# Score and mask products of two attentions, issued as four products of 32 weight columns each

## The chip, the cores and the metric

The kernel runs on one core of a Trainium2 chip. The metric is the device time of one execution in microseconds (us); lower is better. TensorE (PE in the rows) multiplies matrices: weights are loaded into its array of 128 by 128 cells (PEld rows, LDWEIGHTS), then a moving operand streams past them (PE rows, MATMUL) and the result lands in PSUM. VectorE is DVE, ScalarE is ACT, GpSimd is POOL, and SyncE (SP) issues most transfers.

## The reference

Input: 2 sequences of 1024 tokens, 128 features. Two attention layers of 16 heads of 8 features each, the first one causal with rotary positions and a low-rank addition to the q and v weights, the second one without a mask; each is followed by a projection, a residual and layer norms. Then a mixture of 8 experts (hidden size 512, one expert per token).

```python
scores = jnp.einsum('bhqd,bhkd->bhqk', q, k) / jnp.sqrt(jnp.float32(dh))
scores = jnp.where(causal[None, None], jnp.float32(-1000000000.0), scores)   # first attention only
attn = jax.nn.softmax(scores, axis=-1)
out = jnp.einsum('bhqk,bhkd->bhqd', attn, v)
...
x = _layernorm(x + _L0_attn_ref(x, ...), axis=-1)
x = x + _msa(_layernorm(x, ln1_w, ln1_b), w_qkv, w_proj)
x = x + _moe_mlp(_layernorm(x, ln2_w, ln2_b), gate_w, gate_b, w1, w2)
```

## The kernel before

Both attentions are made by the same function, `attention`, called once with `causal=True` and once with `causal=False`. Four heads (`HG`) are treated together; 2 sequences times 4 groups of heads give 8 iterations (`NIT`). q and k are held as stacks of bf16 parts (`qs`, `ks`), so that one product of bf16 operands with 96 or 128 rows gives a score of nearly float32 precision.

Every score is computed twice. First `scores_for_max` (L740) makes a block of 128 queries by up to 512 keys in one of three banks of PSUM (`ring`, printed as `mx`); VectorE takes the row maximum of it (L887), and the maxima are turned (L789), split on GpSimd and sent back into three rows of `qs`. Then `scores` (L753) makes blocks of 128 keys by up to 512 queries with the maximum already subtracted, into `st`; ScalarE takes the exponential of two heads at once (L870) into `probs`, in float32. `values` (L770) multiplies the probabilities of four heads with the values of one block of keys: four products of 32 weight columns, each into its own 32 partitions of the bank `po`, and summed there over the blocks of keys. When a chunk of 512 queries is done, ScalarE copies `po` to `osb` (L861), TensorE turns it with four transposes (L781), and VectorE divides by the sums (L910, L913).

In the causal attention, blocks on the diagonal get the mask by a further product of 128 columns, a bf16 identity times a block of mask values, added into the same bank (L743 for `mx`, L756 for `st`).

An iteration is a list of steps (a chunk of queries and a block of keys): 12 in the causal attention, 16 in the other, so 96 and 128 steps in all. The order in a step is written out by hand: unit 0, the scores of pair 0, unit 1, the scores of pair 1, unit 2, the values of the step before, unit 3, where a unit is one call of `scores_for_max` and a pair is two heads. The units run 14 steps ahead of the scores, possibly in the next iteration. These first 14 steps of units (56 units in each attention) are issued on their own before the loop, in what is called the opening below. TensorE waits for `ring_read` before a unit and for `exp_done` before scores and values; these waits are made by the engine's own queue, in order. The iterations are a loop of two passes over three unrolled iterations, followed by the last two.

The operands of a product decide how TensorE treats it. A product whose weights fill 128 columns uses the whole array. The products of L770 have 32 weight columns and an output that starts at partition 0, 32, 64 or 96: each uses one group of 32 columns of the array. A float32 product of the program appears as two records of the trace (two loads and two products), a bf16 one as one of each.

Of the kernel before, what the change touches and what calls it, by code (L numbers as in the profile page):

```python
# [25 lines left out]
P = 128  # L26
# [10 lines left out]
MROW = 96  # L37
CH = 512
NCH = T // CH
QPC = CH // P  # L40
KB = T // P
VW = 32
# [441 lines left out]
def attention(nc, ctx, block, m, name, causal, projected, sem):  # L484
# [51 lines left out]
    st = [m["st"][:, 2 * CH * s:2 * CH * (s + 1)].rearrange("p (j q) -> p j q", j=2) for s in range(2)]  # L536
    ring = [m["mx"][:, CH * s:CH * (s + 1)] for s in range(RING)]
    po = m["po"]
    qs, ks, vst = m["qs"], m["ks"], m["vst"]
# [38 lines left out]
    def run_steps(engine, step):  # L578

        def body(it, slot, loads):  # L580
            for h in range(CARRY, NS):
                step(it, slot, h, loads)
            if has(it, 1):
                for h in range(CARRY):
                    step(it + 1, (slot + 1) % SLOTS, h, lambda ahead: loads(ahead + 1))

        for h in range(CARRY):
            step(0, 0, h, lambda ahead: ahead // SLOTS + 1)
        run(engine, body)

    def is_int(it, n):
        return isinstance(it, int) and it == n

    def has(it, ahead):
        return not (isinstance(it, int) and it + ahead >= NIT)

    def unit_of(h, k):

        v = h + LEAD
        return v // NS, per * (v % NS) + k  # L600
# [16 lines left out]
    def position(it, slot, e):  # L617

        n = number[e] + FIRST - (missing[it, e] if isinstance(it, int) and it >= NIT - 2 else 0)
        if is_int(it, 0) and n < FIRST + number[TURN_1, "turn_1", 0]:  # L620
            n += 1
        return it * NR + n, (slot * NR + n) % RING

    def last_place():
        n = NIT * NR + FIRST - lacking
        return n, n % RING
# [10 lines left out]
    def emit(some, steps_too):  # L637
# [94 lines left out]
        @block.tensor  # L732
        def _(pe):
            def scores_for_max(slot, u, place):
                j, qb, ck, w = units[u]
                r, bank = place

                pe.wait_ge(ring_read, r + 1)
                diagonal = causal and (qb + 1) * P == ck * CH + w
                mm = nc.tensor.matmul(ring[bank][:, 0:w], qs[0:MROW, slot, qb // QPC, j, qb % QPC * P:qb % QPC * P + P],  # L740
                                      ks[0:MROW, slot, j, ck * CH:ck * CH + w], start=True, stop=not diagonal)
                if diagonal:
                    mm = nc.tensor.matmul(ring[bank][:, w - P:w], m["identb"][:], m["mask_qk"][:], start=False, stop=True)  # L743
                mm.then_inc(ring_ready, 1)

            def scores(it, slot, h, pair):
                qc, kb, q0, w = steps[h]

                pe.wait_ge(exp_done, 2 * NS * it + (2 * h + pair + 1))
                diagonal = causal and kb * P >= qc * CH  # L750
                for jj in range(2):
                    j = 2 * pair + jj
                    mm = nc.tensor.matmul(st[pair][:, jj, 0:w], ks[:, slot, j, kb * P:kb * P + P],  # L753
                                          qs[:, slot, qc, j, q0:CH], start=True, stop=not diagonal)
                    if diagonal:
                        mm = nc.tensor.matmul(st[pair][:, jj, 0:P], m["identb"][:], m["mask_kq"][:], start=False, stop=True)  # L756
                mm.then_inc(st_ready, 1)

            def values(it, slot, h):
                qc, kb, q0, w = steps[h]  # L760
                if h == 0:

                    pe.wait_ge(v_staged, it + 1)
                if kb == 0:

                    pe.wait_ge(o_out, NCH * it + (qc + 1))

                pe.wait_ge(exp_done, 2 * NS * it + (2 * h + 4))
                for j in range(HG):
                    mm = nc.tensor.matmul(po[VW * j:VW * j + VW, q0:CH], vst[:, slot, kb, j, :],  # L770
                                          probs[:, (2 * h + j // 2) % PROBS, j % 2, 0:w],
                                          start=(kb == 0), stop=(h == chunk_end[qc]))
                mm.then_inc(pv_done, 1)

            def turn_outputs(it, qc, place):
                r, bank = place

                pe.wait_ge(o_out, NCH * it + (qc + 2))
                pe.wait_ge(ring_read, r + 1)
                for i in range(CH // P):  # L780
                    mm = nc.tensor.transpose(ring[bank][:, P * i:P * i + P], osb[:, qc, P * i:P * i + P], m["ident"][:])  # L781
                mm.then_inc(ring_ready, 1)

            def turn_maxima(it, slot, c, place):
                r, bank = place

                pe.wait_ge(negmax_ready, NCH * it + (c + 1))
                pe.wait_ge(ring_read, r + 1)
                nc.tensor.transpose(ring[bank][0:HG * QPC, 0:P], negmax[:, slot, c, :], m["ident"][:]  # L789
                                    ).then_inc(ring_ready, 1)  # L790

            if causal and 0 in some:

                pe.wait_ge(projected["v_copied"], B * NCH)
            for r in some:
                it, u, c = opening[r]
                if u == 0:

                    pe.wait_ge(stacks_in[it], STACK_IN)
                if u is None:  # L800
                    turn_maxima(it, it, c, (r, r % RING))
                else:
                    scores_for_max(it, u, (r, r % RING))
            if not steps_too:
                return


            pe.sem_inc(pv_done, 4)

            pe.wait_ge(projected["rest1"], 2 * B * NCH)  # L810
            pe.wait_ge(projected["v_copied"], B * NCH)

            def step(it, slot, h, loads):
                def unit(k):
                    ahead, u = unit_of(h, k)
                    if has(it, ahead):
                        if u == 0:

                            pe.wait_ge(stacks_in[(slot + ahead) % SLOTS], loads(ahead) * STACK_IN)
                        scores_for_max((slot + ahead) % SLOTS, u, position(it, slot, (h, "unit", k)))  # L820

                qc = steps[h][0]
                if h == 0 or h == chunk_end[qc - 1] + 1:

                    pe.wait_ge(mrows_in[qc], M_IN * it + M_IN)
                unit(0)
                scores(it, slot, h, 0)
                unit(1)
                scores(it, slot, h, 1)
                unit(2)  # L830
                if h > 0:
                    values(it, slot, h - 1)
                elif not is_int(it, 0):
                    values(it - 1, (slot - 1) % SLOTS, NS - 1)
                unit(3)
                if h == TURN_1 and not is_int(it, 0):
                    turn_outputs(it - 1, NCH - 1, position(it, slot, (h, "turn_1", 0)))
                if h == TURN_0:
                    turn_outputs(it, 0, position(it, slot, (h, "turn_0", 0)))
                for c, (at, ahead) in enumerate(TURN_M):  # L840
                    if h == at and has(it, ahead):
                        turn_maxima(it + ahead, (slot + ahead) % SLOTS, c, position(it, slot, (h, "turn_m", c)))

            run_steps(pe, step)
            values(NIT - 1, (NIT - 1) % SLOTS, NS - 1)
            turn_outputs(NIT - 1, NCH - 1, last_place())
# [692 lines left out]
```

## Time and profile before

| | |
|---|---|
| median of 3 runs | 912.57 us (912.2 to 916.52) |
| profiled execution, its time | 916.29 us |
| profiled execution, its span (first to last instruction) | 914.5 us |
| first attention, after its opening | 108 to 350 us of the span |
| second attention, after its opening | 430 to 790 us |
| PE busy, DVE busy, ACT busy | 792.7, 650.4, 471.5 us |

A busy TensorE in these rows is an engine with at least one product under way; the end of a product is modelled, so its own duration (0.38 us for 512 columns of bf16) is longer than the distance at which the next one starts. The starts are what sets the pace, and the rows of a timeline have them. Successive records of one line are merged into one row, with their count; a row at the edge of a queried stretch counts only the records that reach into it.

### The profile page before, as it was taken

Reading aid. Unit: us, or ns where it says so; the run is one execution under the profiler, and the core shown is the slowest. Engines: PE = TensorE matmul, PEld = TensorE weight load, DVE = VectorE, ACT = ScalarE, POOL = GpSimd, SP = SyncE. Lnnn points to the kernel's source line nnn. Section 1 sums busy time; section 2 is a strip of 40 time slices with the busy share of each in tenths; the row PEclk is TensorE's granted clock in tenths of the full one; section 3 lists DMA queues with packets and bytes.
Section 4 is the critical chain, followed back from the end, with each engine's and each line's share of the span. In section 5 each row is a group of like instructions: output and inputs, shape, how many; then the busy total and the mean of one; then the engine's idle time right before and its main releaser. Section 6 shows DMA issues by size and latency. Waiting matters only on the chain. (4 is left out here: it accounts for less than half of the span.)

```text
span 914.5 us, 16033 instructions
## 1 busy us (share of the span) xinstructions
PE 792.7 (87%) x4958; PEld 331.2 (36%) x4959; DVE 650.4 (71%) x1364; ACT 471.5 (52%) x588; POOL 190.3 (21%) x338
## 2 busy tenths in 40 slices
PE   4739999979999995579999999899999999970795
PEld 2313444434444434312233333233333332260684
DVE  3939887857887607479888888788888885061364
ACT  1400656536565672401666666566666667820442
POOL 7311121021021103500101010101010101046387
PEclk9955999989999997855999999999999999975798
DMA  4250220120210000430101010010101000462231
GB/s 107 79 149 14 55 44 14 52 55 2 54 50 7 1 2 9 133 109 2 45 10 41 14 39 16 14 42 4 51 1 53 2 1 2 133 184 81 74 90 29
DMA packets 29455, 42.65 MB, mean 47 GB/s; under 512 B 6775, under 2 KB 22280, under 8 KB 28224
## 3 DMA queue, kind: packets, MB, share of 16 engines
q1 hardware_dynamic: 27168, 37.21, 14.9%
q0 software_dynamic: 1600, 3.36, 1.1%
q10 hardware_dynamic: 608, 1.07, 0.5%
q8 instruction: 46, 0.75, 0.3%
q14 instruction: 33, 0.27, 0.1%
HBM read 28.74 MB, written 12.93 MB: 46 GB/s over the span
## 5 line engine op out<-in xcount | busy, mean ns | idle before, releaser
L887 DVE TENSOR_REDUCE a_maxima<-mx 128x1 f32<-128x512 f32 (+3 forms) x896 | 514.3, 628 | 109.2 <-PE mx L743 53.0
L870 ACT ACTIVATE a_probs<-st 128x1024 f32<-128x1024 f32 x448 | 394.4, 931 | 296.0 <-PE st L753 184.9
L740 PE MATMUL mx<-ks,qs 96*128 96x512 bf16 (+3 forms) x896 | 322.8, 389 | 39.2 <-issue 26.0
L753 PE MATMUL st<-qs,ks 128*128 128x512 bf16 (+3 forms) x896 | 254.2, 360 | 1.7 <-ACT a_probs L870 1.5
L770 PE MATMUL po<-a_probs,vst 128*32 128x512 f32 (+3 forms) x1792 | 219.4, 562 | 0.6 <-ACT a_probs L870 0.6
L740 PEld LDWEIGHTS mx<-ks,qs 96*128 96x128 bf16 x896 | 81.9, 99 | 292.7 <-DVE a_maxima L887 207.3
L699 POOL TENSOR_TENSOR a_mparts<-a_mrows,a_zeros 16x128 bf16<-16x128 f32 x32 | 14.2, 444 | 572.1 <-DVEq L903 572.1
L753 PEld LDWEIGHTS st<-qs,ks 128*128 128x128 bf16 x896 | 84.9, 99 | 85.8 <-ACT a_probs L870 21.5
L770 PEld LDWEIGHTS po<-a_probs,vst 128*32 128x32 f32 x1792 | 35.3, 108 | 83.0 <-issue 72.6
L743 PE MATMUL mx<-mask_qk,identb 128*128 128x128 bf16 x256 | 58.1, 237 | 0.0
L756 PE MATMUL st<-mask_kq,identb 128*128 128x128 bf16 x256 | 50.8, 221 | 0.0
L910 DVE RECIPROCAL a_sums<-mx 128x16 f32<-128x16 f32 x32 | 8.1, 254 | 53.0 <-PE mx L781 52.8
L1463 DVE COPY moe_w<-w 128x512 f32 x23 | 11.0, 479 | 35.6 <-PE st L1307 31.9
L1323 ACT ACTIVATE moe_xs<-st,a_lb,a_lw 128x128 f32<-128x128 f32 x23 | 10.5, 458 | 43.5 <-PE st L1281 43.5
L1281 PE MATMUL st<-ident,moe_taken 128*128 128x128 f32 x23 | 6.9, 298 | 28.0 <-DMA moe_taken<-slots 28.0
L1307 PE MATMUL st<-moe_xs,moe_w 128*128 128x128 f32 x184 | 27.1, 293 | 1.5 <-ACT moe_xs L1323 0.6
L743 PEld LDWEIGHTS mx<-mask_qk,identb 128*128 128x128 bf16 x256 | 26.5, 103 | 2.9 <-issue 0.3
L756 PEld LDWEIGHTS st<-mask_kq,identb 128*128 128x128 bf16 x256 | 25.2, 98 | 3.5 <-issue 0.2
L468 POOL TENSOR_TENSOR a_probs<-a_rest,a_probs 128x512 bf16<-128x512 f32 x16 | 18.3, 1154 | 36.4 <-ACT a_probs L442 36.4
L1289 PE MATMUL mx<-w,moe_hidden 128*128 x184 | 25.0, 279 | 0.8 <-DVE moe_total L1470 0.6
L1307 PEld LDWEIGHTS st<-moe_xs,moe_w 128*128 128x128 f32 x184 | 23.6, 201 | 4.8 <-issue 3.3
L1388 POOL DMA_INDIRECT out<-moe_y,moe_taken x23 | 23.5, 1024 | 5.7 <-issue 5.7
(159 smaller groups left out, 538.3 us busy)
## 6 DMA issues: line engine op xcount, KB each, us to landing
qs<-parts_q SPq DMA_DIRECT2D x48, 192.0 KB
ks<-parts_k SPq DMA_DIRECT2D x48, 192.0 KB
w<-in_L_ffn_w SPq DMA_DIRECT2D x8, 512.0 KB, 7.6
parts_q<-a_probs SPq DMA_DIRECT2D x12, 256.0 KB, 4.4
parts_k<-a_probs SPq DMA_DIRECT2D x12, 256.0 KB, 4.6
slots<-no_token SPq DMA_DIRECT2D x1, 2955.5 KB, 12.2
moe_taken<-slots SPq DMA_DIRECT2D x23, 128.5 KB, 2.1
qs<-a_mparts SPq DMA_DIRECT2D x96, 4.0 KB, 1.7
```

Source lines behind the costliest of these rows:

```text
L468: nc.gpsimd.tensor_tensor(parts[:, which, 2, cols], rest[:, n % 2, :], parts[:, which, 1, cols], ALU.subtract).then_inc(part3, 1)
L699: nc.gpsimd.tensor_tensor(mparts[:, slot, c, 0, :], src, zeros[:], ALU.add).then_inc(m_split, 1)
L740: mm = nc.tensor.matmul(ring[bank][:, 0:w], qs[0:MROW, slot, qb // QPC, j, qb % QPC * P:qb % QPC * P + P], ks[0:MROW, slot, j, ck * CH:ck ...
L743: mm = nc.tensor.matmul(ring[bank][:, w - P:w], m["identb"][:], m["mask_qk"][:], start=False, stop=True)
L753: mm = nc.tensor.matmul(st[pair][:, jj, 0:w], ks[:, slot, j, kb * P:kb * P + P], qs[:, slot, qc, j, q0:CH], start=True, stop=not diagonal)
L756: mm = nc.tensor.matmul(st[pair][:, jj, 0:P], m["identb"][:], m["mask_kq"][:], start=False, stop=True)
L770: mm = nc.tensor.matmul(po[VW * j:VW * j + VW, q0:CH], vst[:, slot, kb, j, :], probs[:, (2 * h + j // 2) % PROBS, j % 2, 0:w], start=(kb = ...
L870: nc.scalar.activation(probs[:, (2 * h + pair) % PROBS, :, 0:w], st[pair][:, :, 0:w], ACT.Exp).then_inc(exp_done, 1)
L887: nc.vector.tensor_reduce(maxima[:, slot, qb // QPC, QPC * j + qb % QPC, ck:ck + 1], ring[bank][:, 0:w], X, ALU.max).then_inc(ring_read, 1)
L1289: mm = nc.tensor.matmul(mx[:, CH * slot:CH * slot + P], hidden[:, slot, c, :], w["w2"][:, bass.ds(e, 1), c, :].rearrange("p o d -> p (o d) ...
L1307: mm = nc.tensor.matmul(st[:, CH * slot + P * c:CH * slot + P * c + P], w1[:, slot, P * c:P * c + P], xs[:, slot, :], start=True, stop=True)
L1388: nc.gpsimd.indirect_dma_start(out=to, out_offset=bass.IndirectOffsetOnAxis(taken[:, k, ROW - 1:ROW].bitcast(I32), 0), in_=y[:, k, :], in_ ...
```

## The change

Each product of `scores_for_max` and `scores`, and each mask product, becomes four: the same moving operand, 32 of the 128 weight columns, and the 32 partitions of the output that belong to them. All operands, results, semaphores and waits stay what they were; the wait stands before the first of the four, the signal behind the last. `VW` is 32 and `P` is 128.

```diff
                 diagonal = causal and (qb + 1) * P == ck * CH + w
-                mm = nc.tensor.matmul(ring[bank][:, 0:w], qs[0:MROW, slot, qb // QPC, j, qb % QPC * P:qb % QPC * P + P],
-                                      ks[0:MROW, slot, j, ck * CH:ck * CH + w], start=True, stop=not diagonal)
-                if diagonal:
-                    mm = nc.tensor.matmul(ring[bank][:, w - P:w], m["identb"][:], m["mask_qk"][:], start=False, stop=True)
+                for c in range(0, P, VW):
+                    q = qb % QPC * P + c
+                    mm = nc.tensor.matmul(ring[bank][c:c + VW, 0:w], qs[0:MROW, slot, qb // QPC, j, q:q + VW],
+                                          ks[0:MROW, slot, j, ck * CH:ck * CH + w], start=True, stop=not diagonal)
+                for c in range(0, P, VW) if diagonal else ():
+                    mm = nc.tensor.matmul(ring[bank][c:c + VW, w - P:w], m["identb"][:, c:c + VW], m["mask_qk"][:],
+                                          start=False, stop=True)
                 mm.then_inc(ring_ready, 1)
...
-                    mm = nc.tensor.matmul(st[pair][:, jj, 0:w], ks[:, slot, j, kb * P:kb * P + P],
-                                          qs[:, slot, qc, j, q0:CH], start=True, stop=not diagonal)
-                    if diagonal:
-                        mm = nc.tensor.matmul(st[pair][:, jj, 0:P], m["identb"][:], m["mask_kq"][:], start=False, stop=True)
+                    for c in range(0, P, VW):
+                        mm = nc.tensor.matmul(st[pair][c:c + VW, jj, 0:w], ks[:, slot, j, kb * P + c:kb * P + c + VW],
+                                              qs[:, slot, qc, j, q0:CH], start=True, stop=not diagonal)
+                    for c in range(0, P, VW) if diagonal else ():
+                        mm = nc.tensor.matmul(st[pair][c:c + VW, jj, 0:P], m["identb"][:, c:c + VW], m["mask_kq"][:],
+                                              start=False, stop=True)
                 mm.then_inc(st_ready, 1)
```

The order on TensorE around a values block (L770) and the transposes of the outputs (L781) in the second attention. Before (the size is output partitions by columns; REGISTER_ALU rows compute a number to wait for):

```order
L740 MATMUL mx<-ks,qs 128x512
L770 MATMUL po<-a_probs,vst 32x512 x4
L738 REGISTER_ALU
L740 MATMUL mx<-ks,qs 128x512
L778 REGISTER_ALU
L779 REGISTER_ALU
L781 MATMUL mx<-ident,a_osb 128x128 x4
L738 REGISTER_ALU
L740 MATMUL mx<-ks,qs 128x512
L749 REGISTER_ALU
L753 MATMUL st<-qs,ks 128x512 x2
```

The same place on TensorE in the changed kernel, where L742 and L757 are the two score products, L775 the values and L786 the transposes:

```order
L742 MATMUL mx<-ks,qs 32x512 x4
L775 MATMUL po<-a_probs,vst 32x512 x4
L738 REGISTER_ALU
L742 MATMUL mx<-ks,qs 32x512 x4
L783 REGISTER_ALU
L784 REGISTER_ALU
L786 MATMUL mx<-ident,a_osb 128x128 x4
L738 REGISTER_ALU
L742 MATMUL mx<-ks,qs 32x512 x4
L752 REGISTER_ALU
L757 MATMUL st<-qs,ks 32x512 x8
```

The order of the work is the same. Before, the values block was the only work in column groups and stood between products of the whole array; now the transposes are the only work of the whole array and stand between products in column groups.

On TensorE in a diagonal step of the first attention, before:

```order
L749 REGISTER_ALU
L753 MATMUL st<-qs,ks 128x384
L756 MATMUL st<-mask_kq,identb 128x128
L753 MATMUL st<-qs,ks 128x384
L756 MATMUL st<-mask_kq,identb 128x128
L738 REGISTER_ALU
L740 MATMUL mx<-ks,qs 128x384
L743 MATMUL mx<-mask_qk,identb 128x128
```

and in the changed kernel (L760 and L745 are the mask products):

```order
L752 REGISTER_ALU
L757 MATMUL st<-qs,ks 32x384 x4
L760 MATMUL st<-mask_kq,identb 32x128 x4
L757 MATMUL st<-qs,ks 32x384 x4
L760 MATMUL st<-mask_kq,identb 32x128 x4
L738 REGISTER_ALU
L742 MATMUL mx<-ks,qs 32x384 x4
L745 MATMUL mx<-mask_qk,identb 32x128 x4
```

A score product and its mask product each become a round of four, and the mask's round follows the score's in the same four column groups.

## Rows read from the trace of the kernel before

**Rows 1.** The page: TensorE's busy time over the whole span.

```profile
PE 792.7 (87%) x4958; PEld 331.2 (36%) x4959; DVE 650.4 (71%) x1364; ACT 471.5 (52%) x588; POOL 190.3 (21%) x338
```

**Rows 2.** Busy time by stretch: both attentions after their openings, and the second's opening.

```profile
core 0: us, PE busy (x) PEld busy (x) DVE busy (x) ACT busy (x) POOL busy (x), PEclk, DMA share, GB/s
...
108.00:350.00 242.00, 231.73 (x1926) 106.13 (x1925) 167.16 (x371) 143.66 (x197) 31.02 (x74) 0.99 0.11 28
...
430.00:790.00 360.00, 356.50 (x2010) 109.35 (x2008) 296.27 (x514) 247.16 (x263) 35.21 (x84) 0.99 0.11 30
...
392.00:430.00 38.00, 35.94 (x64) 6.87 (x65) 35.33 (x60) 1.02 (x1) 2.16 (x5) 0.50 0.16 53
```

**Rows 3.** Groups of TensorE's products: out<-in, shapes, count, busy us, mean ns.

```profile
L740 PE MATMUL mx<-ks,qs 96*128 96x512 bf16 (+3 forms) x896 | 322.8, 389 | 39.2 <-issue 26.0 <-DMA ks<-parts_k 8.9 <-DVE a_maxima L887 2.8
L753 PE MATMUL st<-qs,ks 128*128 128x512 bf16 (+3 forms) x896 | 254.2, 360 | 1.7 <-ACT a_probs L870 1.5
L770 PE MATMUL po<-a_probs,vst 128*32 128x512 f32 (+3 forms) x1792 | 219.4, 562 | 0.6 <-ACT a_probs L870 0.6
...
L743 PE MATMUL mx<-mask_qk,identb 128*128 128x128 bf16 x256 | 58.1, 237 | 0.0
L756 PE MATMUL st<-mask_kq,identb 128*128 128x128 bf16 x256 | 50.8, 221 | 0.0
...
L781 PE MATMUL mx<-ident,a_osb 128*128 128x128 f32 x128 | 19.6, 275 | 1.4 <-ACT a_osb L861 1.4
...
L789 PE MATMUL mx<-ident,a_negmax 128*16 128x128 f32 x32 | 9.4, 292 | 0.1
```

**Rows 4.** Timeline of TensorE over one step of the second attention: start, duration.

```profile
502.60 0.38 PE L740 MATMUL mx<-ks,qs 96*128 96x512 bf16 x1
...
502.91 1.06 PE L770 MATMUL po<-a_probs,vst 128*32 128x512 f32 x8
...
503.36 0.61 PE L770 MATMUL po<-a_probs,vst 128*32 128x512 f32 x4
503.91 0.60 PE L740 MATMUL mx<-ks,qs 96*128 96x512 bf16 x2
...
505.44 0.38 PE L740 MATMUL mx<-ks,qs 96*128 96x512 bf16 x1
505.74 0.64 PE L770 MATMUL po<-a_probs,vst 128*32 128x512 f32 x4
```

**Rows 5.** Timeline of TensorE in the first attention, where products are narrow.

```profile
132.55 0.42 PE L770 MATMUL po<-a_probs,vst 128*32 128x128 f32 x8
132.90 0.28 PE L740 MATMUL mx<-ks,qs 96*128 96x256 bf16 x1
...
340.48 0.22 PE L753 MATMUL st<-qs,ks 128*128 128x128 bf16 x1
...
340.75 0.22 PE L756 MATMUL st<-mask_kq,identb 128*128 128x128 bf16 x1
```

**Rows 6.** Timeline: a values block while the granted clock was 0.50.

```profile
583.17 1.07 PE L770 MATMUL po<-a_probs,vst 128*32 128x512 f32 x2
...
584.03 1.08 PE L770 MATMUL po<-a_probs,vst 128*32 128x512 f32 x4
```

**Rows 7.** Timeline around a turn of the maxima, in the second attention.

```profile
533.56 0.39 PE L740 MATMUL mx<-ks,qs 96*128 96x512 bf16 x1
533.79 0.27 PE L789 MATMUL mx<-ident,a_negmax 128*16 128x128 f32 x1
```

**Rows 8.** Weight loads: two groups (mean ns of one), and one block's in the timeline.

```profile
L770 PEld LDWEIGHTS po<-a_probs,vst 128*32 128x32 f32 x1792 | 35.3, 108 | 83.0 <-issue 72.6 <-ACT a_probs L870 5.5 <-ACT a_osb L861 3.4
...
L1307 PEld LDWEIGHTS st<-moe_xs,moe_w 128*128 128x128 f32 x184 | 23.6, 201 | 4.8 <-issue 3.3 <-ACT moe_xs L1323 0.8
...
502.91 0.16 PEld L770 LDWEIGHTS po<-a_probs,vst 128*32 128x32 f32 x8 [0.42 <-issue]
```

**Rows 9.** The page's queue that carries instructions, and TensorE's densest microsecond (columns as Rows 2).

```profile
q8 instruction: 46, 0.75, 0.3%
...
340.70:341.70 1.00, 1.00 (x21) 0.41 (x18) 0.00 (x0) 0.66 (x2) 0.00 (x0) 1.00 0.00 0
```

## The prediction

> **What bounds the kernel now.** I read the page first: PE is busy 87% of the span [rows 1]. Then the stretches: in the two attentions after their openings PE is busy 231.73 of 242 us and 356.50 of 360 us, at a granted clock of 0.99, while DVE has 296.27 and ACT 247.16 us of work in the 360 [rows 2]. These 602 us are bound by TensorE; in the second attention 64 us of slack stand between it and the next engine. The opening of the second attention is another matter: the clock is 0.50, and DVE is busy 35.33 of 38 us, so the row maxima set its pace. What follows the attentions does not contain the changed lines.
>
> Busy time does not tell the pace of TensorE, since product ends are modelled; starts do. In a plain step of the second attention [rows 4] the values block starts at 502.91, its second pass at 503.36, the first product of the whole array at 503.91, the eighth at 505.44 and the next values block at 505.74. From this I read three things.
>
> A product of the whole array with 512 columns takes (505.44 − 503.91)/7 = 0.219 us. With 128 columns, five starts lie between 340.48 and 340.75 [rows 5], so 0.054 us each. The difference is 0.165/384 = 0.43 ns for a column, about one cycle of 2.4 GHz (0.417), so 512 columns stream for 0.213 us and the rest, 0.005 us or less, is what one product costs on top.
>
> Work in four column groups is truly parallel: eight float32 records of two passes each are done in 1.00 us; one after another they would stream for 8 × 2 × 0.213 = 3.4 us.
>
> Going over from the whole array to groups, and back, costs time. The last product before the block starts 0.31 us ahead of it (502.60 to 502.91) instead of 0.213, so 0.10 us are lost. The two passes have a period of 0.45 us, so the block should last 0.91 and lasts 1.00: 0.09 us lost on the way back. Together 0.19 us a block. The Trainium skill, page "TensorEngine Tiling", section Key Properties, says that changing the tiling mode drains TensorE; by that rule, the trace agrees, with 0.19 us for the pair.
>
> **The change part by part.**
>
> (a) Changes of mode removed. There are 1792/8 = 224 values blocks [rows 3], and around each the products are now in column groups too: 224 × 0.19 = −42.6 us.
>
> (b) Every whole product becomes a round of four. Its price depends on what a round costs beyond its streaming. The nearest rows are the values' rounds at full clock: 0.45 us for 2 × 512 columns [rows 4], so 0.45 − 0.427 = 0.026 us on top. The narrow block has two rounds of 2 × 128 columns and one way back in 0.35 us [rows 5]: (0.35 − 0.09)/2 = 0.13, less 0.107, leaves 0.023 us. So it is a constant of some 0.026 us a round, whatever the width, against 0.004 us for a whole product. The other bound is the values block at the clock of 1.2 GHz: 583.17 to 584.03 is 0.86 us [rows 6], and 2 × 512 columns at 1.2 GHz stream for 0.853, so there a round costs under 0.01 us on top. The ends are therefore 0.003 and 0.026 us; I take 0.026, since the attentions run at 0.99 of the clock, as do the rows that show it, though these rows are float32 and no row has a bf16 product in column groups. Outside the openings there are 1792 − 112 = 1680 score products and about 512 − 40 = 472 mask products [rows 3]. At +0.022 us each, 2152 rounds make +47.3 us.
>
> (c) Changes of mode added. The transposes stay on the whole array. There are 128/4 = 32 groups of L781 and 32 of L789 [rows 3], three of the latter in openings. Today L740 is followed by a transpose after 0.23 us [rows 7], hardly more than a plain product, so nothing is paid there. Now each such group stands between column groups: about 60 × 0.18 = +10.8 us (0.19 less what is paid today).
>
> (d) Waits. The wait stands before the first of four, so the other three queue behind it, as does everything later on TensorE, as before. The signal comes with the last of four, which starts some 0.02 us after the first (eight loads of 0.108 us are done in 0.16 us [rows 8], so starts in column groups are (0.16 − 0.108)/7 = 0.007 us apart). VectorE reads three banks deep and has slack, so this costs nothing; if that cover were gone, it would be 0.02 us a unit, 17 us in all. ACT's few waits in diagonal steps swallow some of what PE loses there, some 1 us.
>
> (e) Openings. VectorE is the bound [rows 2] and hides a longer round: nothing; without that cover 112 × 0.03 = 3 us.
>
> (f) Issue. A plain step has 16 + 16 = 32 loads and products now and 80 after, 28 a microsecond. The densest microsecond today has 21 + 18 = 39 records [rows 9]. The instruction queue moved 46 packets in 0.3% of 16 engines' span, 0.95 us each [rows 9]; if all were TensorE's, the 9917 records growing by 3 × 2304 × 2 = 13824 would make 110 of them, one in 6 to 8 us. Covered by the queue's running ahead, so nothing; a stall of 1 us for each new packet would be 60 us.
>
> The sum: −42.6 + 47.3 + 10.8 − 1 = +14.5, say +15 us. Against the profiled execution that is 916.3 + 15 = 931.3. That execution is 3.7 us above the median of 912.57, so I forecast 912.6 + 15 = 927.5 us, with 920 to 940 for this case alone.
>
> The sum breaks even where a round costs (42.6 + 1 − 10.8)/2152 = 0.015 us more than a whole product, that is 0.019 us on top of its streaming. This one number decides the sign.
>
> **The rivals.**
>
> *Rounds as tight as whole products* (on the other side). The mechanism: the next load for a column group is fully hidden behind the product under way in it, so a bf16 round starts at 0.216 to 0.22 us distance. For it: the slow-clock block shows no such cost [rows 6], and bf16 operands are half as wide as float32 ones. Against it: both widths at full clock show it [rows 4, 5]. Then (b) is about 0 and the sum is −42.6 + 10.8 = −32: 881 us, range 876 to 893. VectorE would be busy 296 of about 341 us, so it doesn't take over. It decides below 0.019 us a round. Chance 0.27.
>
> *Something in between.* A round costs only the stagger of its four starts. The rows put that at 0.02 us (d), so the sum is near zero: 893 to 920, chance 0.13. The Trainium skill, page "TensorE: Matmul & The Clock Gate", section Measured speedup vs the span model, gives a pack of tiles the duration of one product plus about 4 ns for each further tile. By that rule a round would be 12 ns on top, an estimate of 2152 × 0.008 = +17 in place of +47, and 898 us; the trace's stagger is larger than that.
>
> *Narrow rounds bound by their loads.* A load of 32 columns takes 108 ns and one of 128 float32 columns 201 [rows 8], so 96 columns more take about 93 ns and 32 columns some 27 to 31. If the four loads of a round go one after another, a round can't be shorter than about 0.11 us, against the 0.08 that (b) gives a mask. With some 600 rounds of 128 columns that is +18 us more: 945 us, range 940 to 960. Against it: eight loads of a values block are done within 0.16 us [rows 8]. The Trainium skill, "TensorEngine Tiling", section Restrictions, says that column tiling disables the fast weight load, which speaks for this rival; wide rounds of 0.24 us hide it in either case. Chance 0.13.
>
> *Larger costs*: instructions that arrive late as in (f), or a clock that drops to 1.2 GHz although PE works on, as in the opening [rows 2]. 970 us and more; nothing in the attentions' rows speaks for it. Chance 0.05. That leaves 0.42 for the forecast.
>
> **How the numbers follow.** The likeliest case gives 927.5. The range is 878 to 948: it takes in the two bounds of the round's cost and the body of the load rival, and leaves out the edge of the tight case, the upper half of the load rival and the larger costs. About 0.5% (4.6 us) is what a measurement of this kernel can tell from no change. Faster: 0.27 and most of the case in between, 0.35. Same: 0.06. Slower: 0.59.
>
> **What would show it.** In the profile after, a plain step of the second attention should have: values block to next round 0.91 instead of 1.00 us, last round to values block 0.24 instead of 0.31, and rounds of 512 columns at 0.24 instead of 0.219, so the step stays at 2.83 us. A mask round should take 0.08 us. Around each transpose group 0.1 us should be lost on either side. The first attention should be longer by about 10 us, the second by about 4. I am wrong if bf16 rounds follow at under 0.23 us, if they are over 0.25, or if the clock in the attentions falls below 0.99.

## The result

The changed kernel takes 887.04 us (median of 4 runs, 885.44 to 890.6) against 912.93 us for the kernel before (now over 4 runs): a ratio of 0.970, interval 0.968 to 0.973. It is 26 us faster; 15 us slower was forecast, with 878 to 948 as the range and 0.35 as the chance of faster. The measured time lies in the range, on the other side of zero; it is within the rival "rounds as tight as whole products" (876 to 893).

The profiled execution took 888.27 us, its span is 886.4. First the page of the changed kernel, then its stretches (both end earlier than in [rows 2], and the second begins earlier), and the groups that answer to [rows 3].

```profile
PE 756.7 (85%) x11870; PEld 379.7 (43%) x11871; DVE 647.9 (73%) x1364; ACT 470.8 (53%) x588; POOL 190.9 (22%) x338
...
q8 instruction: 101, 1.65, 0.8%
```

```profile
108.00:340.00 232.00, 217.25 (x5165) 118.82 (x5158) 162.49 (x355) 141.62 (x196) 30.61 (x72) 0.99 0.12 30
...
420.00:770.00 350.00, 343.40 (x4975) 143.78 (x4971) 296.76 (x519) 255.08 (x271) 35.43 (x84) 0.98 0.12 32
```

```profile
L742 PE MATMUL mx<-ks,qs 96*32 96x512 bf16 (+3 forms) x3584 | 333.4, 387 | 39.1 <-issue 26.4 <-DMA ks<-parts_k 8.6 <-DVE a_maxima L892 3.2
L757 PE MATMUL st<-qs,ks 128*32 128x512 bf16 (+3 forms) x3584 | 261.9, 361 | 3.2 <-ACT a_probs L875 2.7
L775 PE MATMUL po<-a_probs,vst 128*32 128x512 f32 (+3 forms) x1792 | 214.9, 549 | 4.4 <-issue 3.7
```

Busy time says little: the two score groups are even a little busier than before, although the kernel is faster. The starts tell it. This is the changed kernel's timeline for one step of the second attention, at the place of [rows 4]; a row x4 is one round, x8 two.

```profile
502.14 0.39 PE L742 MATMUL mx<-ks,qs 96*32 96x512 bf16 x4
502.36 1.03 PE L775 MATMUL po<-a_probs,vst 128*32 128x512 f32 x8
...
502.79 0.60 PE L775 MATMUL po<-a_probs,vst 128*32 128x512 f32 x4
...
503.22 0.60 PE L742 MATMUL mx<-ks,qs 96*32 96x512 bf16 x8
...
504.74 0.39 PE L742 MATMUL mx<-ks,qs 96*32 96x512 bf16 x4
504.96 0.60 PE L775 MATMUL po<-a_probs,vst 128*32 128x512 f32 x4
```

Eight rounds of 512 columns start between 503.22 and 504.96, so 0.218 us each: the pace of whole products. The last round is followed by the values block after 0.22 us instead of 0.31, and the block lasts 0.86 us instead of 1.00. The step takes 2.60 us instead of 2.84. Also the two float32 passes of the values, which the change does not touch, are now 0.43 us apart instead of 0.45.

The transposes pay for it, as forecast. Around a turn of the maxima (compare [rows 7]), in the second attention of the changed kernel:

```profile
519.50 0.39 PE L742 MATMUL mx<-ks,qs 96*32 96x512 bf16 x4
519.83 0.28 PE L794 MATMUL mx<-ident,a_negmax 128*16 128x128 f32 x1
520.03 0.40 PE L742 MATMUL mx<-ks,qs 96*32 96x512 bf16 x4
```

The turn comes 0.33 us after the round instead of 0.23, and the next product 0.20 us after the turn. Before, that product followed the turn of [rows 7] after 0.11 us:

```profile
533.90 0.38 PE L740 MATMUL mx<-ks,qs 96*128 96x512 bf16 x1
```

From the first exponential of an attention to the first one of its last step, the first attention takes 243.4 us instead of 250.5, the second 345.5 instead of 367.0; the openings, from their first product to the first of `scores`, are as they were (28.2 and 28.5 us, 34.2 and 34.2). So the second gained 21.5 us and the first only 7.1. The timeline of the first shows where a part went: after the jump back to the loop's second pass, TensorE now waits twice for instructions.

```profile
190.85 0.66 PE L786 MATMUL mx<-ident,a_osb 128*128 128x128 f32 x4
194.85 0.40 PE L742 MATMUL mx<-ks,qs 96*32 96x512 bf16 x4 [3.35 <-issue]
...
195.96 0.60 PE L775 MATMUL po<-a_probs,vst 128*32 128x256 f32 x4
199.56 0.41 PE L775 MATMUL po<-a_probs,vst 128*32 128x256 f32 x2 [3.00 <-issue]
```

### The profile page after: what moved, and what is told of

Same layout as the page of the kernel before. It is cut to its first block and busy times, and to the rows that moved or that the text cites. A ratio compares the mean times of both kernels' runs of the same rounds, so it can differ in the third digit from the quotient of the medians.

```text
span 886.4 us, 29857 instructions
## 1 busy us (share of the span) xinstructions
PE 756.7 (85%) x11870; PEld 379.7 (43%) x11871; DVE 647.9 (73%) x1364; ACT 470.8 (53%) x588; POOL 190.9 (22%) x338
## 5 line engine op out<-in xcount | busy, mean ns | idle before, releaser
L742 PE MATMUL mx<-ks,qs 96*32 96x512 bf16 (+3 forms) x3584 | 333.4, 387 | 39.1 <-issue 26.4
L757 PE MATMUL st<-qs,ks 128*32 128x512 bf16 (+3 forms) x3584 | 261.9, 361 | 3.2 <-ACT a_probs L875 2.7
L775 PE MATMUL po<-a_probs,vst 128*32 128x512 f32 (+3 forms) x1792 | 214.9, 549 | 4.4 <-issue 3.7
L742 PEld LDWEIGHTS mx<-ks,qs 96*32 96x32 bf16 x3584 | 99.9, 97 | 222.1 <-DVE a_maxima L892 103.6
L757 PEld LDWEIGHTS st<-qs,ks 128*32 128x32 bf16 x3584 | 95.8, 97 | 80.0 <-ACT a_probs L875 22.4
L775 PEld LDWEIGHTS po<-a_probs,vst 128*32 128x32 f32 x1792 | 53.8, 111 | 43.2 <-issue 5.7
L745 PE MATMUL mx<-mask_qk,identb 128*32 128x128 bf16 x1024 | 62.6, 236 | 1.0 <-issue 1.0
L760 PE MATMUL st<-mask_kq,identb 128*32 128x128 bf16 x1024 | 52.7, 220 | 0.0
L745 PEld LDWEIGHTS mx<-mask_qk,identb 128*32 128x32 bf16 x1024 | 30.1, 102 | 19.3 <-issue 16.7
L760 PEld LDWEIGHTS st<-mask_kq,identb 128*32 128x32 bf16 x1024 | 28.1, 97 | 3.5 <-issue 0.5
```

The lines of the kernel that those rows point to most:

```text
L742: mm = nc.tensor.matmul(ring[bank][c:c + VW, 0:w], qs[0:MROW, slot, qb // QPC, j, q:q + VW], ks[0:MROW, slot, j, ck * CH:ck * CH + w], sta ...
L745: mm = nc.tensor.matmul(ring[bank][c:c + VW, w - P:w], m["identb"][:, c:c + VW], m["mask_qk"][:], start=False, stop=True)
L757: mm = nc.tensor.matmul(st[pair][c:c + VW, jj, 0:w], ks[:, slot, j, kb * P + c:kb * P + c + VW], qs[:, slot, qc, j, q0:CH], start=True, st ...
L760: mm = nc.tensor.matmul(st[pair][c:c + VW, jj, 0:P], m["identb"][:, c:c + VW], m["mask_kq"][:], start=False, stop=True)
```

## The experiments

A change of mode is here TensorE's going over from products of one width of column group to another, the whole array being one such width. The theory at this point: the gain is all changes of mode that are gone, and a round costs no more than a whole product once the mode is set. The rival: products in groups are cheaper by themselves. Each kernel was timed beside the kernel before, which took 914.57 us beside the first four.

**Only `scores` in column groups.** The kernel before, with the second half of the change alone (its masks too); `scores_for_max` stays on the whole array.

```diff
-                    mm = nc.tensor.matmul(st[pair][:, jj, 0:w], ks[:, slot, j, kb * P:kb * P + P],
-                                          qs[:, slot, qc, j, q0:CH], start=True, stop=not diagonal)
+                    for c in range(0, P, VW):
+                        mm = nc.tensor.matmul(st[pair][c:c + VW, jj, 0:w], ks[:, slot, j, kb * P + c:kb * P + c + VW],
+                                              qs[:, slot, qc, j, q0:CH], start=True, stop=not diagonal)
...
```

> Only the products of `scores` and their masks are issued in column groups; those of `scores_for_max` stay on the whole array. A step then changes mode three times and back (scores, scores, values) instead of once. If the gain of the full change came from changes of mode that are gone (the theory), this loses 2 x about 0.2 us in each TensorE-bound step, a plain step of the second attention goes from 2.84 to 3.2 us, and the time is 970 to 1005 us. If products in column groups are cheaper by themselves (the rival), half of the change brings half of its gain: 895 to 905 us. Either way the first round after a change of mode should be followed at 0.227 us, and the next at 0.218.

Measured: 991.7 us, ratio 1.084 (1.081 to 1.088). The timeline of this kernel, second attention:

```profile
601.33 0.38 PE L740 MATMUL mx<-ks,qs 96*128 96x512 bf16 x1
601.64 0.61 PE L754 MATMUL st<-qs,ks 128*32 128x512 bf16 x8
602.19 0.39 PE L740 MATMUL mx<-ks,qs 96*128 96x512 bf16 x1
602.51 0.62 PE L754 MATMUL st<-qs,ks 128*32 128x512 bf16 x8
```

Each entry into groups takes 0.31 or 0.32 us instead of 0.22, and each pair of rounds 0.55 until the next whole product instead of 0.44. A plain step is 3.27 us, 0.43 more than before for two more pairs: 0.22 us a pair. Half of the change makes the kernel 77 us slower, where the rival wanted 895 to 905 us; the rival is out. Within a pair of rounds the second starts 0.228 us after the first, 0.010 more than in the steady state, with starts in neighbouring groups 3.5 ns apart.

**Only `scores_for_max` in column groups.** The first half of the change alone (its masks too).

```diff
+                for c in range(0, P, VW):
+                    q = qb % QPC * P + c
+                    mm = nc.tensor.matmul(ring[bank][c:c + VW, 0:w], qs[0:MROW, slot, qb // QPC, j, q:q + VW],
+                                          ks[0:MROW, slot, j, ck * CH:ck * CH + w], start=True, stop=not diagonal)
...
```

> Only the products of `scores_for_max` and their masks are issued in column groups; those of `scores` stay on the whole array. A step changes mode twice and back instead of once. Theory (changes of mode): one more pair of 0.2 us a step, a plain step of 3.0 us, 930 to 960 us. Rival (groups are cheaper by themselves): 895 to 905 us.

Measured: 956.97 us, ratio 1.047 (1.043 to 1.050); a plain step takes 3.03 us, 0.19 more than before, for one more pair. In this kernel's timeline the values block again stands between rounds, not between whole products:

```profile
600.29 0.40 PE L742 MATMUL mx<-ks,qs 96*32 96x512 bf16 x4
600.51 1.03 PE L773 MATMUL po<-a_probs,vst 128*32 128x512 f32 x8
601.37 0.61 PE L742 MATMUL mx<-ks,qs 96*32 96x512 bf16 x8
602.14 0.38 PE L756 MATMUL st<-qs,ks 128*128 128x512 bf16 x1 [0.16 <-issue]
```

It is entered after 0.22 us and lasts 0.86, as in the full change, in a kernel that is slower than before. The price hangs on the neighbours.

**Two groups of 64 columns in place of four of 32.** From the changed kernel, with `GC` for `VW` in both functions; `values` stays at 32.

```diff
+GC = 64
...
-                for c in range(0, P, VW):
+                for c in range(0, P, GC):
                     q = qb % QPC * P + c
-                    mm = nc.tensor.matmul(ring[bank][c:c + VW, 0:w], qs[0:MROW, slot, qb // QPC, j, q:q + VW],
+                    mm = nc.tensor.matmul(ring[bank][c:c + GC, 0:w], qs[0:MROW, slot, qb // QPC, j, q:q + GC],
...
```

> The changed kernel with two products of 64 weight columns in place of four of 32; the values stay at 32. Theory, in the form that any change of group size drains the array: the drains around each values block are back, a plain step of the second attention takes 2.84 us and the time is that of before, 905 to 915 us. In the form that only going to and from the whole array drains: a plain step of 2.60 us and 884 to 890 us.

Measured: 926.48 us, ratio 1.013 (1.010 to 1.016). The plain step takes 2.85 us, 0.01 more than before: the first form of the theory holds, and a change of group size costs as much as one to the whole array. The time is outside the 905 to 915 expected. I had left out that the turns of outputs and maxima now lie between two changes as well; at 60 × 0.18 = 11 us they would account for it. The timeline of this kernel around a values block:

```profile
600.43 0.38 PE L743 MATMUL mx<-ks,qs 96*64 96x512 bf16 x2
600.74 1.07 PE L776 MATMUL po<-a_probs,vst 128*32 128x512 f32 x8
...
601.73 0.62 PE L743 MATMUL mx<-ks,qs 96*64 96x512 bf16 x4
```

0.31 us into the block, 0.99 until the next round: the numbers of [rows 4]. The Trainium skill, page "TensorEngine Tiling", section Key Properties, says that changing the mode, and not just the tile, drains TensorE; by that rule, the trace agrees for 64 against 32 columns too.

**Turns in column groups as well.**

```diff
                 for i in range(CH // P):
-                    mm = nc.tensor.transpose(ring[bank][:, P * i:P * i + P], osb[:, qc, P * i:P * i + P], m["ident"][:])
+                    for c in range(0, P, VW):
+                        mm = nc.tensor.matmul(ring[bank][c:c + VW, P * i:P * i + P],
+                                              osb[:, qc, P * i + c:P * i + c + VW], m["ident"][:], start=True, stop=True)
...
-                nc.tensor.transpose(ring[bank][0:HG * QPC, 0:P], negmax[:, slot, c, :], m["ident"][:]
-                                    ).then_inc(ring_ready, 1)
+                nc.tensor.matmul(ring[bank][0:HG * QPC, 0:P], negmax[:, slot, c, :], m["ident"][:],
+                                 start=True, stop=True).then_inc(ring_ready, 1)
```

> The changed kernel, with the turns of outputs and maxima also in column groups, as float32 products with the identity instead of transposes. Theory: the 0.1 us before and after each of the 64 groups of turns is gone (13 us in all), and in exchange the turns stream twice as long (4 x 0.21 instead of 4 x 0.11 us for outputs, 0.21 instead of 0.11 us for maxima), some 17 us in all: 885 to 895 us, with no distance over 0.23 us between the round before a turn and the turn. Rival (the 0.31 us before a turn is not a drain but belongs to the turn itself): the distance stays at 0.31 us and the time is 900 us or more.

Measured: 889.9 us, ratio 0.973 (0.969 to 0.977), no difference from the change that can be told. A turn of the outputs in this kernel:

```profile
517.03 0.41 PE L742 MATMUL mx<-ks,qs 96*32 96x512 bf16 x4
517.25 1.07 PE L787 MATMUL mx<-ident,a_osb 128*32 128x128 f32 x32
518.13 0.42 PE L742 MATMUL mx<-ks,qs 96*32 96x512 bf16 x4
```

The turn follows the round after 0.22 us, so the 0.1 us before it belongs to the change of mode, and the rival, that it belongs to the turn itself, is out. But the turn now takes 0.88 us until the next round, where it took 0.59 with its way back in the changed kernel, so what the changes of mode cost is spent again.

**The loop written out.** The next question is why the first attention gained so little. The kernel before was 913.07 us beside the next three kernels.

```diff
-        with engine.Fori(0, (NIT - 2) // SLOTS) as i:
-            for k in range(SLOTS):
-                body(SLOTS * i + k, k, lambda ahead: loads(i, k + ahead))
-        for it in (NIT - 2, NIT - 1):
+        for it in range(NIT):
```

The changed kernel with this edit:

> The changed kernel with the loop over iterations written out in full (no jump back). Theory (TensorE waits for instructions behind each jump back, and now also at other places, since it consumes 2.2 times as many): the 6.4 us of idle time around the jump in the first attention and the 4.7 us in the second are gone, with the slow clock behind them; what is left are waits of 1 us at some places: 872 to 880 us. Rival (these waits are not for instructions behind a jump): 885 to 890 us.

Measured: 867.75 us, ratio 0.950 (0.948 to 0.952), below the range expected. The kernel before with it:

> The kernel before with the loop over iterations written out in full. Theory: its two waits behind the jumps back (5.0 and 3.0 us) and some slow clock behind them are gone: 902 to 906 us, and no other wait for instructions in the attentions. So the column groups should gain more against this kernel (26 to 30 us) than they did with the loop. Rival: 912 us.

Measured: 904.2 us, ratio 0.990 (0.988 to 0.991), as expected; the difference between the two, 36.5 us, is more than the 26 to 30 expected. The waits of TensorE for instructions, per attention ("us in total, times, longest"): in the kernel before

```profile
PE mx L740 <- issue: 5.0, 1, 5.0
...
PE mx L740 <- issue: 3.0, 1, 3.0
```

and in the changed kernel, three groups in the first attention and one in the second:

```profile
PE mx L742 <- issue: 4.3, 2, 3.3
PE po L775 <- issue: 3.7, 2, 3.0
...
PE mx L745 <- issue: 1.0, 2, 0.7
...
PE mx L742 <- issue: 4.7, 2, 3.0
```

That is 8.0 us before and 13.7 us after, of which 11.0 us lie behind the two jumps; the unrolled changed kernel has none. The trace bears out that they are waits for instructions: in the changed kernel each of these waits, behind a jump or not, ends 1.4 to 1.8 us after a packet of 16 KB of the instruction queue has landed (at 193.1 and 198.2 us for the two shown in the section on the result, which end at 194.85 and 199.56). Slow clock behind the waits adds to them. In the changed kernel the granted clock is 1.00 until 196 us, the waits end at 199.6, and then it is

```profile
200.00:204.00 4.00, 4.00 (x60) 1.73 (x56) 2.03 (x5) 1.26 (x2) 1.74 (x5) 0.59 0.22 82
204.00:208.00 4.00, 4.00 (x88) 2.09 (x84) 3.61 (x7) 3.38 (x5) 0.45 (x1) 1.00 0.03 7
```

In the kernel before, the clock was already down to 0.57 from 196 to 204 us, so the slow clock behind a wait is no new cost. The loop's jump and what comes with it cost the kernel before 8.9 us (913.07 to 904.2) and the changed one 19.3 (887.04 to 867.75).

The edit takes out more than the jump: the numbers to wait for become constants, and the changed kernel has 27305 instructions on all engines in place of 29857. The traces say where the time was. In the fifth and sixth iterations, which lie inside the loop and away from the jump, the first attention is at most 0.3 us shorter without the loop, the second 0.1. In the fourth, where the jump is, they are 8.2 and 7.2 us shorter, and in the second and third of the first attention, which have the waits away from the jump, 3.9 and 1.1.

**Maxima turned in groups, unrolled** (the second part of the edit to the turns, on the unrolled changed kernel).

> The unrolled changed kernel with the turns of the maxima (not those of the outputs) also in column groups, as float32 products with the identity. Theory: 29 turns lose two changes of mode of 0.1 us each and stream 0.1 us longer: 2 to 4 us below the unrolled one, 869 to 878 us, the fastest of all. Rival: no difference beyond 1 us.

Measured: 867.15 us, ratio 0.949 (0.947 to 0.951): no difference from 867.75, so the rival holds. Comparing the two traces step by step, the steps with such a turn in the second attention are 0.10 us shorter, as they should be, and the steps behind them 0.10 us longer. What makes them longer stays open.

**One pass over six iterations** (on the changed kernel; 913.1 us for the kernel before beside it).

```diff
-        with engine.Fori(0, (NIT - 2) // SLOTS) as i:
-            for k in range(SLOTS):
-                body(SLOTS * i + k, k, lambda ahead: loads(i, k + ahead))
+        with engine.Fori(0, (NIT - 2) // SLOTS // 2) as i:
+            for k in range(2 * SLOTS):
+                body(2 * SLOTS * i + k, k % SLOTS, lambda ahead: loads(2 * i, k + ahead))
```

> The changed kernel with its loop of two passes over three iterations made a loop of one pass over six: the jump back stands in the program and is not taken, and numbers to wait for are constants. Theory (the jump taken is what costs): as the unrolled one, 866 to 871 us, no wait for instructions over 0.3 us in the attentions. Rival (the loop's own instructions cost): 875 us or more.

Measured: 868.07 us, ratio 0.951 (0.950 to 0.953), with no wait for instructions in the attentions. A loop whose jump is never taken costs nothing that shows; here too the numbers to wait for are constants, so that what they cost together with the jump is not told apart by an experiment, only by the iterations above.

**The changed kernel once more.**

> The changed kernel once more, for its trace alone. If the waits for instructions of about 1 us away from the jump (at 122, 134 and 155 us of the span) are made by where the program stands in its buffer, they are at the same places again; if by other transfers that happen to be under way, they are elsewhere or gone. About 887 us.

Measured: 885.96 us. The waits behind the jump are there again (3.3 and 1.8 us in the first attention, 3.6 in two pieces in the second). Away from the jump, the two longest, which ended at 123.59 and 135.56 us, are gone. The other two, which ended at 151.71 and 156.43 us, are there again at the same two mask products (now at 149.22 and 153.68 us; 0.35 and 0.39 us long, where they were 0.34 and 0.66), and a third of 0.38 us is new at 252.83. So neither answer holds alone: some of these waits are tied to a place in the program, the longest are not. That they all vanish with the jump, although they lie before it in time, stays unexplained.

## Why the prediction was wrong

**What bounds the kernel** was right: TensorE's starts set the pace of both attentions, and VectorE did not take over. It left out the steps that ScalarE bounds, under (d).

**(a) Changes of mode removed** was the right mechanism, and mis-sized: 0.19 us a block forecast. In a plain step, where nothing else changed, the whole difference is 2.84 − 2.60 us, in the mean over the plain steps of the second attention 0.235 (0.234 in this pair of traces, 0.236 in the unrolled pair).

**(b) The price of a round is the step that failed.** I took the 0.026 us on top of the values' rounds as what every round in column groups costs, and put 47 us on 2152 rounds. Measured: 0.218 us a round of 512 columns, nothing more than a whole product. A mask round is as cheap: in the changed kernel's first attention it is followed after 0.05 us.

```profile
121.44 0.23 PE L760 MATMUL st<-mask_kq,identb 128*32 128x128 bf16 x4
121.49 0.29 PE L742 MATMUL mx<-ks,qs 96*32 96x256 bf16 x4
```

(The prediction's 0.45 − 0.427 is 0.023 as it is written; 0.026 is right with the distance unrounded, 0.453.)

The 0.026 us belonged to the first round behind a change of mode. Every values block at full clock in the trace of before stood behind one, so the only distance I could read, first pass to second, was never that of the steady state. With the mode kept, the same float32 rounds are 0.43 us apart; with `scores` alone in groups, the bf16 rounds behind a change are 0.228 and not 0.218 apart. I had the contrary row in hand, the block at the slow clock with under 0.01 us on top [rows 6], called it a bound, and preferred the rows that agreed in number but all had the same neighbours. (The block at the slow clock had them too, so what it shows is that the 0.026 us is no fixed cost of a round, not where it comes from; why it is missing at 1.2 GHz was not tested.) So (b) is 0 and its 0.026 us is one more piece of (a): 224 × 0.235 = −53 us.

**(c) Changes of mode added** was right in kind and about right in size: 0.10 us before the turn and, for the maxima, 0.09 behind it (0.20 instead of 0.11). For the outputs it is 0.15 behind it: 0.59 us from the turn to the next product instead of 0.44. Some of this comes back in the steps beside it: an undisturbed iteration of the second attention gained 3.2 us, where sixteen plain steps would give 3.8, so its four groups cost some 0.13 us each. The 60 groups make 8 us in this way, 10.8 by the forecast.

**(d) Waits** was half right. The three queued products and the later signal cost nothing that shows. But I let ScalarE's waits give back 1 us, and in the first attention some steps are its own. ScalarE in the changed kernel, over the fifth step of an iteration:

```profile
119.82 1.94 ACT L875 ACTIVATE a_probs<-st 128x1024 f32<-128x1024 f32 x2 [1.85 <-PE st L760]
121.64 0.60 ACT L866 ACTIVATE a_osb<-po 128x512 f32<-128x512 f32 x1
122.12 1.53 ACT L875 ACTIVATE a_probs<-st 128x768 f32<-128x768 f32 x2
```

Two exponentials and a copy without a gap from 119.82 to 122.12: 2.30 us, the length of this step in the kernel before as well. The first step of an iteration gains 0.11 us instead of 0.24. Over 8 iterations these two lose 8 × (0.24 + 0.13) = 3 us.

The same happens at the end of each attention, which the forecast had overlooked. The units run 14 steps ahead, so the last 14 steps have none, and ScalarE is nearly full: it is busy 26.52 of the 29 us from 739 to 768 us of the changed kernel. The last four steps of the second attention take 1.98 us each instead of 2.09. The last iteration of the second attention gained 1.4 us where the undisturbed ones gained 3.2, that of the first 0.7 where the undisturbed ones gained 1.7: some 3 us more.

**(e) Openings** was right: unchanged.

**(f) Issue** was wrong, in the other direction. The mean rate was no problem, and 101 packets are close to the 110 estimated. But new waits along the way came after all, 2.7 us in the first attention, and I had not looked at the two long waits behind the jump, which lay open in the trace of before. In the first attention TensorE now runs for 1.1 us behind the first wait (194.85 to 195.96) and then stands again until the next packet has come. With the loop written out, the gain of the column groups is 36.5 us; with it, 26: some 10 us, of which the two traces show 13.7 − 8.0 = 5.7 as longer waits.

Put together: −53 + 10.8 + 3 + 3 + 10 = −26, as measured. The agreement is closer than the terms are known, as (c) could be 8. Since (f) is itself a difference of measured times, the test of the other terms is the unrolled pair: −53 + 10.8 + 3 + 3 = −36, against −36.5.

**The rivals.** The tight one gave 881 us by −32; it is the case that occurred, and it was 6 us too low: it lacked 10 us of (a), and 16 us of (d), the last steps and (f) on the other side. Something in between did not occur: the four starts of a round are spread over 0.009 us, yet rounds follow each other at 0.218. The narrow rounds bound by their loads did not occur. A bf16 load takes 111 ns for 64 columns (two groups of 64), 97 ns for 32 (the change) and took 99 ns for the whole 128 (before):

```profile
L758 PEld LDWEIGHTS st<-qs,ks 128*64 128x64 bf16 x1792 | 98.7, 111 | 77.8 <-ACT a_probs L876 21.1 <-issue 4.4 <-DMA qs<-a_mparts 0.4
```

The Trainium skill's rule that column tiling disables the fast weight load ("TensorEngine Tiling", Restrictions) agrees with half the columns taking longer than all of them; but the loads of the four groups overlap: those of the round at 121.49 us start within 0.011 us of each other, as soon as the round before them does, and rounds 0.055 us long follow without a gap.

## What to carry to other kernels

Where two kinds of products alternate on TensorE, the one in column groups and the other on the whole array, each change back and forth costs about 0.24 us here around a block of two float32 passes, and 0.19 to 0.25 around the other blocks measured; giving all of them the same group width removes it, and splitting a whole product into four column groups costs nothing in steady state. Doing it for a part of them made it worse. A per-instruction price read next to a change of state may be the change's own: look for a row with other neighbours before multiplying it by thousands. And with 2.4 times the loads and products, the loop with its jump became dearer, 19.3 instead of 8.9 us; here writing the loop out was worth 19 us on top, and the unrolled changed kernel at 867.75 us is 5% below the kernel before.

## What the runs showed that was not expected

Column groups can run independently of each other. In the changed kernel, instructions came late within a values block, and one group fell behind by itself; the others' next round starts almost with it:

```profile
133.83 1.03 PE L775 MATMUL po<-a_probs,vst 128*32 128x512 f32 x6
135.56 0.62 PE L775 MATMUL po<-a_probs,vst 128*32 128x512 f32 x1 [0.70 <-issue]
135.67 0.40 PE L742 MATMUL mx<-ks,qs 96*32 96x512 bf16 x3
...
136.02 0.59 PE L775 MATMUL po<-a_probs,vst 128*32 128x512 f32 x1
...
136.45 0.38 PE L742 MATMUL mx<-ks,qs 96*32 96x512 bf16 x1
```

A values block has eight records, and the first row holds only six. Three groups begin the next round at 135.67, while the fourth still has two passes of the values to make, at 135.56 and 136.02, and begins that round only at 136.45.
